# Keys and values of an attention stage as three products of rounded parts

### Which function is being tuned?

```python
q = (layernorm(x) @ Wq + bq)          # x: (128, 128, 256)
k = (ctx @ Wk + bk)                   # ctx: (128, 128, 256)
v = (ctx @ Wv + bv)                   # then split in 16 heads of 16
scores = einsum('bhqd,bhkd->bhqk', q, k) / 4 + rel_emb[:, i - j + 124]
x = x + einsum('bhqk,bhkd->bhqd', softmax(scores), v)
n = layernorm(x)
out = x + shared_ffn(n) + routed_ffn(n)   # 16 experts, top 128 of 1024 tokens each
```

### What was edited?

The context comes in by pairs of batches. ScalarE rounds a pair's context to its high part (`ctx_hi`), and GpSimd subtracts that from the context to get the low part (`ctx_lo`). The weights of K and V are split once at the start (`weights_hi`, `weights_lo`) and lie in buffers that the FFN uses later. `project_k` makes one half of the heads' columns for both batches of a pair, so one call stands in each round, and `project_v` makes V for one batch; both are three products per chunk. K has half of the `low` bank of `o_ps` as its place and no longer shares `front` with Q. The normalisation of the input goes from VectorE to GpSimd, and the first inverse roots are made for a pair at once. The loops go by eight batches, there are eight input buffers, and the order of work in `body` of TensorE, VectorE and GpSimd changes as shown.

```diff
 def batches(eng, body):
 
-
-
-    for b in range(-5, 8):
-        body(b, b % 4)
-    with eng.Fori(2, B // 4 - 2) as i:
-        for s in range(4):
-            body(4 * i + s, s)
+    for b in range(-7, 8):
+        body(b, b % 8)
+    with eng.Fori(1, B // 8 - 1) as i:
+        for s in range(8):
+            body(8 * i + s, s)
     for b in range(B - 8, B + 3):
-        body(b, b % 4)
...
+        xt = [sb(f"xt{s}", [P, D]) for s in range(8)]
...
+        ct = [sb(f"ct{k}", [P, DC, 2, S]) for k in range(2)]
         wq_s = sb("wq_s", [P, DC, D])
-        wk_s = sb("wk_s", [P, DC, D])
-        wv_s = sb("wv_s", [P, DC, D])
...
+            def first_roots(b, s):
+                k = s // 2 % 2
+                pool.wait_ge(stats1, b + 2)
+                pool.tensor_tensor(rs1[k][:, :, 1], mv1[k][:, :, 1], epsc[:, :], ALU.add).then_inc(eps1, 1)
+                pool.wait_ge(eps1, pair(b, s) + 1)
+                pool.tensor_tensor(rs1[k][:, :, 0], rs1[k][:, :, 1], ppow[:, :], ALU.pow).then_inc(rstd1, 1)
...
+            def norm_in(b, s):
+                k = s // 2 % 2
+                ready, used = count(pool, pair(b, s) + 1), count(pool, b - 1)
+                pool.wait_ge(par0, 4)
+                pool.wait_ge(rstd1, ready)
+                wait(pool, t_done, used)
+                pool.tensor_scalar(xn[s % 2][:, :], xt[s % 8][:, :], mv1[k][:, s % 2, 0:1], rs1[k][:, s % 2, 0:1],
+                                   ALU.subtract, ALU.mult).then_inc(xn_done, 1)
+
+            def ctx_lo(b, s):
+                ready, used = count(pool, pair(b, s) + 1), count(pool, b - 6)
+                pool.wait_ge(par0, 4)
+                pool.wait_ge(chi_done, ready)
+                wait(pool, v_done, used)
+                pool.tensor_tensor(c_lo[s // 2 % 4], ct[s // 2 % 2][:, :, :, :], c_hi[s // 2 % 4].bitcast(fp32),
+                                   ALU.subtract).then_inc(clo_done, 1)
...
             def body(b, s):
-                if live(b - 1):
-                    residual(b - 1, s - 1)
-                if live(b + 4):
-                    inverse_root(b + 4, s + 4, stats1, mv1, rs1, eps1, rstd1)
                 if live(b + 3):
-                    keep_residual(b + 3, s + 3)
-                if live(b - 1):
-                    inverse_root(b - 1, s - 1, stats2, mv2, rs2, eps2, rstd2)
-                    second_norm(b - 1, s - 1)
+                    norm_in(b + 3, s + 3)
+                if s % 2 == 0:
+                    if live(b - 1):
+                        residual(b - 1, s - 1)
+                    if live(b + 4):
+                        first_roots(b + 4, s + 4)
+                    if live(b - 1):
+                        inverse_root(b - 1, s - 1, stats2, mv2, rs2, eps2, rstd2)
+                        second_norm(b - 1, s - 1)
+                else:
+                    if live(b + 2):
+                        keep_residual(b + 2, s + 2)
+                    if live(b - 1):
+                        residual(b - 1, s - 1)
+                    if live(b + 3):
+                        keep_residual(b + 3, s + 3)
+                    if live(b - 1):
+                        inverse_root(b - 1, s - 1, stats2, mv2, rs2, eps2, rstd2)
+                        second_norm(b - 1, s - 1)
+                    if live(b + 5) and not (isinstance(b, int) and b == -5):
+                        ctx_lo(b + 5, s + 5)
...
-            def project(w, src, o):
+            def project_q(b, s):
+                pe.wait_ge(xT_done, b + 1)
+                if isinstance(b, int) and b == 0:
+                    pe.wait_ge(wq_ld, 16)
                 for m in range(DC):
                     for c in range(DC):
-                        last = pe.matmul(front[:, o + m, :], w[:, c, m * P:(m + 1) * P], src[:, c, :],
+                        last = pe.matmul(front[:, m, :], wq_s[:, c, m * P:(m + 1) * P], xT[s % 2][:, c, :],
                                          start=c == 0, stop=c == DC - 1)
-                return last
-
-            def project_qk(b, s):
-                pe.wait_ge(xT_done, b + 1)
-                if isinstance(b, int) and b == 0:
-                    project(wq_s, xT[0], 0).then_inc(qk_done, 1)
-                    return
-                pe.wait_ge(c_ld[s % 4], 16 * rounds(b, s, 4))
-                project(wq_s, xT[s % 2], 0)
-                project(wk_s, ct[s % 4], DC).then_inc(qk_done, 1)
-
-            def first_keys():
-                pe.wait_ge(c_ld[0], 16)
-                pe.wait_ge(wqk_ld, 16 * 2)
-                project(wk_s, ct[0], DC)
+                last.then_inc(q_done, 1)
+
+            def project_k(h, s):
+
+                m = s % 2
+                if isinstance(h, int) and h == 0:
+                    pe.wait_ge(wlo_done, 1)
+                pe.wait_ge(clo_done, pair(h, s) + 1)
+                wait(pe, ke_done, h)
+                wait(pe, oT_done, h - 3)
+                parts = [(w, x, c) for c in range(DC) for w, x in ((wk_hi, c_hi), (wk_hi, c_lo), (wk_lo, c_hi))]
+                for n, (w, x, c) in enumerate(parts):
+                    last = pe.matmul(k_ps, w[:, c, m * P:(m + 1) * P], x[s // 2 % 4][:, c, :, :],
+                                     start=n == 0, stop=n == len(parts) - 1)
+                last.then_inc(k_done, 1)
 
...
+                    pe.wait_ge(wlo_done, 2)
+                pe.wait_ge(clo_done, pair(b, s) + 1)
+                parts = [(x, w, c) for c in range(DC) for x, w in ((c_hi, wv_hi), (c_hi, wv_lo), (c_lo, wv_hi))]
+                for n, (x, w, c) in enumerate(parts):
+                    last = pe.matmul(v_ps, x[s // 2 % 4][:, c, s % 2, :], w[:, c, :],
+                                     start=n == 0, stop=n == len(parts) - 1)
                 last.then_inc(v_done, 1)
...
             def weigh_values(b, s):
                 pe.wait_ge(v1_done, b + 1)
                 wait(pe, oT_done, b)
+                pe.wait_ge(ke_done, b + 4 if below(b, B - 3) else B)
...
                 if live(b + 2):
                     transposes(b + 2, s + 2)
                 if live(b):
                     probs_T(b, s, 0)
+                    probs_T(b, s, 1)
                 if live(b - 1):
                     weigh_values(b - 1, s - 1)
-                if live(b):
-                    probs_T(b, s, 1)
                 if live(b + 2):
-                    project_qk(b + 2, s + 2)
+                    project_q(b + 2, s + 2)
                 if live(b - 1):
                     outputs_back(b - 1, s - 1)
-                if s == 2 and live(b - 3) and below(b, B):
+                if s % 4 == 2 and live(b - 3) and below(b, B):
                     logits(b - 3)
                 if live(b + 1):
                     project_v(b + 1, s + 1)
+                if live(b + 3):
+                    project_k(b + 3, s + 3)
+                if live(b):
+                    probs_T(b, s, 2)
                 if live(b - 2) and below(b, B + 1):
                     rows_T(b - 2, s - 2)
                 if live(b):
                     probs_T(b, s, 3)
-                    probs_T(b, s, 2)
...
+            def first_ctx_hi():
+                act.wait_ge(c_ld[0], 16)
+                act.activation(c_hi[0], ct[0][:, :, :, :], ACT.Copy).then_inc(chi_done, 1)
+
+            def ctx_hi(b, s):
+                act.wait_ge(c_ld[s // 2 % 2], 16 * rounds(b, s, 4))
+                wait(act, v_done, b - 6)
+                act.activation(c_hi[s // 2 % 4], ct[s // 2 % 2][:, :, :, :], ACT.Copy).then_inc(chi_done, 1)
+
+            def weights_hi(hi, src, ld):
+                act.wait_ge(ld, 16)
+                act.activation(hi, src, ACT.Copy).then_inc(whi_done, 1)
...
+                if s % 2 == 0 and live(b + 6) and not (isinstance(b, int) and b == -6):
+                    ctx_hi(b + 6, s + 6)
...
-            def queries_and_keys(b, s):
-                dve.wait_ge(qk_done, b + 1)
-                wait(dve, s_done, b - 1)
-                if isinstance(b, int) and b == 0:
+                dve.wait_ge(x_ld[s % 8], 16 * rounds(b, s, 8))
+                wait(dve, xn_done, b - 3)
+                dve.bn_stats(st1[s % 2][:, :], xt[s % 8][:, :]).then_inc(var1, 1)
+                ready = count(dve, b + 1)
+                dve.wait_ge(v1_made, 5)
+                dve.wait_ge(var1, ready)
+                dve.bn_aggr(mv1[s // 2 % 2][:, s % 2, :], st1[s % 2][:, :]).then_inc(stats1, 1)
+
+            def queries(b, s):
+                dve.wait_ge(q_done, b + 1)
+                wait(dve, s_done, b - 3)
+                dve.scalar_tensor_tensor(qk[s // 2 % 2][:, s % 2, :, 0, :], front[:, 0:DC, :], scale[:, 0:1],
+                                         bq_neg[:, :].rearrange("p (c o) -> p c o", o=1).to_broadcast([P, DC, P]),
+                                         ALU.mult, ALU.add).then_inc(qT_done, 1)
+
+            def keys(h, s):
+                m = s % 2
+                dve.wait_ge(k_done, h + 1)
+                wait(dve, s_done, h - m - 2)
```

(153 more changed lines are left out.)

6 lines of the change are left out of this document (3 added, 3 removed).

### Where does the old version spend its time?

How to read it: one execution, slowest core, us unless ns; L and a number is a source line. 1 busy time by engine, 2 the same in 40 slices (tenths; PEclk the granted TensorE clock), 3 DMA queues, 4 the chain that set the end, 5 groups by cost and what they waited for, 6 DMA issues and landing times.

```text
span 2779.5 us, 68166 instructions
## 1 busy us (share of the span) xinstructions
PE 2714.8 (98%) x22036; PEld 2328.9 (84%) x22036; DVE 1872.0 (67%) x6920; ACT 1539.6 (55%) x3850; POOL 1238.7 (45%) x1435
## 2 busy tenths in 40 slices
PE   8999999999999999999999999999999999999998
PEld 6777777777777777888888888888888888888887
DVE  8999999999999998676444445555555555555553
ACT  6888888888888888433333333333333333333332
POOL 3444444444444444000000026666666666666664
PEclk9999999999999999999999999999999999999999
DMA  3222222222222222423322234444444444444433
GB/s 114 79 79 79 79 77 77 81 79 80 79 77 78 81 79 85 142 91 104 102 91 91 91 99 82 82 84 83 82 84 84 84 84 83 83 84 83 84 61 42
DMA packets 222833, 235.12 MB, mean 85 GB/s; under 512 B 22000, under 2 KB 201584, under 8 KB 222576
## 3 DMA queue, kind: packets, MB, share of 16 engines
q1 hardware_dynamic: 172720, 165.61, 18.9%
q0 software_dynamic: 49152, 67.14, 14.7%
q10 hardware_dynamic: 832, 0.53, 0.1%
HBM read 130.44 MB, written 102.76 MB: 84 GB/s over the span
## 4 chain that ended last, share of the span: by engine, by line
PE 80%; DVE 13%; issue 6%; DVEq 0%; POOL 0%; ACT 0%; DMA 0%; ACTq 0%; POOLq 0%
PE bank L1036 38%; PE high L1057 20%; PE high L395 7%; DVE sc L673 4%; PE bank L371 4%; PE low L414 3%; DVE qk L660 3%; PE low L336 2%; PE low L1021 2%; PE low L330 1%; PE high L405 1%; DVE att L687 1%; DVE xn L647 1%; DVE st L634 1%; DVE nmax L673 1%
## 5 line engine op out<-in xcount | busy, mean ns | idle before, releaser
L548 ACT ACTIVATE pr<-sc,nmax 128x128 f32<-128x128 f32 x2048 | 651.5, 396 | 0.0
L1036 PE MATMUL bank<-xhi,whi 128*128 128x512 f32 x1536 | 605.3, 394 | 0.6 <-issue 0.5
L1036 PE MATMUL bank<-xhi,wlo 128*128 128x512 f32 x1536 | 598.3, 390 | 0.0
L1036 PE MATMUL bank<-xlo,whi 128*128 128x512 f32 x1536 | 597.9, 389 | 0.0
L980 POOL DMA_INDIRECT out<-yo,idx x256 | 423.1, 1653 | 304.7 <-DVE yo L1335 200.9
L673 DVE CUSTOM_DVE_ANT_0 sc<-bank,nbias 128x128 f32<-128x128 f32 x2048 | 460.4, 285 | 23.8 <-issue 17.7
L1146 ACT ACTIVATE nbias<-bank 128x512 f32<-128x512 f32 x384 | 229.0, 596 | 441.1 <-PE bank L1036 440.9
L960 POOL DMA_INDIRECT inp<-normed_rows,idx x256 | 279.7, 1092 | 428.4 <-DVE xlo L1296 315.0
L1317 DVE TENSOR_TENSOR hlo<-nbias,hhi 128x512 fp32r<-128x512 f32 x384 | 265.9, 693 | 270.2 <-ACT hhi L1152 270.2
L1152 ACT ACTIVATE hhi<-nbias 128x512 fp32r<-128x512 f32 x384 | 242.9, 632 | 360.6 <-DVE nbias L1310 360.5
L1057 PE MATMUL high<-whi,hlo 128*128 128x256 f32 x1520 | 430.1, 283 | 0.0
(11 more groups left out here) (105 smaller groups left out, 4097.3 us busy)
## 6 DMA issues: line engine op xcount, KB each, us to landing
xt<-in_x SPq DMA_DIRECT2D x128, 128.0 KB, 2.1
ct<-in_ctx SPq DMA_DIRECT2D x128, 128.0 KB, 2.1
x_rows<-x SPq DMA_DIRECT2D x128, 128.0 KB, 1.7
normed_rows<-x SPq DMA_DIRECT2D x128, 128.0 KB, 1.7
normed_rows_transposed<-x2T SPq DMA_DIRECT2D x128, 128.0 KB, 1.7
inp<-normed_rows_transposed SPq DMA_DIRECT2D x32, 512.0 KB, 5.2
res<-x_rows SPq DMA_DIRECT2D x32, 512.0 KB, 4.7
out<-yo SPq DMA_DIRECT2D x32, 512.0 KB, 3.3
```

The source lines that it names most:

```text
L548: act.activation(pr[s % 2][:, g, j, :], sc[s % 2][:, g, j, :], ACT.Exp, bias=nmax[s % 2][:, g, j:j + 1], scale=-1.0).then_inc(exp_done[g], 1)
L1036: last = pe.matmul(bank[:, :], w[k][ws][:, c * F + f * P:c * F + (f + 1) * P], x[s][:, c, :], start=m == 0, stop=m == len(parts) - 1)
```

### How long did it take before?

| | |
|---|---|
| time, median of 3 (lowest to highest) | 2780.99 us (2780.98 to 2781.53) |
| profiled execution: time, span | 2781.27 us, 2779.5 us |
| busy over the span | TensorE 2714.8 us (98%), VectorE 1872.0 (67%), ScalarE 1539.6 (55%), GpSimd 1238.7 (45%) |
| granted TensorE clock | 0.998 of full speed |
| GpSimd, one 128x256 tensor_scalar (second normalisation) | 1228 ns in the attention stage |
| GpSimd, one 128x256 tensor_tensor (residual) | 734 ns |
| VectorE, one 128x256 K eviction | 475 ns in the attention stage |

### What was expected?

TensorE was taken to set the pace in the attention stage. Savings of 0.32 + 0.21 = 0.53 us a batch, 68 us over 128 batches, less 26 us of new waits and 2 us of startup, gave 40 us: 2741 us, range 2702 to 2777.

### Faster or slower?

The kernel now needs 1.3% more time.

The changed kernel took 2819.65 us (median of 4, 2813.56 to 2821.72) against 2781.06 us before: a ratio of 1.0132, 95% interval 1.012 to 1.0145. The profiled execution took 2818.73 us.

What follows compares the result with a forecast made beforehand.

Steps and rivals of the forecast that it cites:

- The cheaper products: K and V on TensorE: twelve rounded products take 1.46 us instead of 1.78 for whole ones, removing 0.32 us a batch.
- The wait for the output's normalisation: TensorE waits 0.21 us a batch for VectorE's output normalisation; most of that should go.
- The new waits: ScalarE's rounding ahead of the exponentials and VectorE's K eviction just before the scores: 0.2 us a batch, 26 us.
- VectorE's two K evictions: On VectorE, the two K evictions keep their size while one normalisation of 0.41 us goes.
- The way to the other side: Rounding, exponentials, transposes and GpSimd's queue make TensorE wait 0.6 us more a batch: 2790 us; slower by over 0.2%: 0.09.

### Why was the prediction wrong?

**The cause of the loss.** The changed kernel took 2819.65 us instead of 2781.06 because its attention loop holds eight batches instead of four. At each of the 13 branches back the engines had to fetch the loop's start again; TensorE stopped for about 3.3 and 1.2 us and then ran at a granted clock of 0.50 of full speed for some microseconds. With the same kernel's loop written out on every engine the time was 2724.36 us: the branches back cost 95.3 us, 7.3 us each. The kernel before with nothing changed but a loop of eight took 2849.21 us against 2782.03.

**The step that failed.** The prediction added up what one round gains and loses (products, evictions, waits) and multiplied it by 128 batches. It had no term for the branch back between rounds, though the diff showed the loop's body doubling. The forecast was 2741 us, with a range of 2702 to 2777. The 95.3 us left out are more than twice the 40 us it forecast as the gain.

**How the 7.3 us come about.** TensorE does 96 matmuls and 96 weight loads in a round of the attention stage, as its timeline counts them: 768 instructions in four rounds, 1,536 in eight, with waits on top. With four rounds the trace shows no instruction transfer from 300 to 900 us; with eight it shows 75 on one queue and 91 on another. 600 us are 8.3 iterations of 72 us, so the first queue, the one that goes with TensorE's loop, brings 9 blocks of 1.23 MB / 75 = 16.4 KB in each. The stops of 3.29 and 1.21 us make 4.5 us of an iteration. The slow stretch behind them adds 0.86 us on the 32 products that weigh the values (1.87 instead of 1.01 us), 0.92 us on Q (2.01 instead of 1.09), and 0.88 us on seven transposes of probabilities (1.65 us, where four took 0.44 us before the stop, so 7 x 0.11 = 0.77): 2.7 us. Together 7.2 us of the 7.3.

The Trainium skill, "Runtime: NRT & Kernel Launch", section "Instruction fetch mechanics", says that instruction memory is refilled in blocks of 16 KiB by the sequencer's own queue, that running straight on is mostly hidden, and that a taken branch whose target is not in the current window has to wait for a fetch. The trace agrees on the blocks of TensorE's queue (16.4 KB; the second queue moves 0.75 MB / 91 = 8.2 KB at a time), on running straight on (the written-out kernel moved 60 of them from 300 to 900 us and had no wait over 1.0 us from 130 to 1050 us) and on the wait after the branch (3.3 us in the looped one). On the size of the window it doesn't. The same section gives TensorE room for 2,048 instructions and speaks of a window of two such blocks, each of 256 instructions; here a body estimated at 1,536 plus its waits was fetched anew each time, and one of 768 plus its waits, which is already more than two blocks, was not. The measurement decides.

**It isn't TensorE alone.** With only TensorE written out the kernel took 2776.62 us, with only TensorE looped 2806.94 us. In the first, ScalarE stopped 13 times for up to 2.3 us and VectorE 14 times for up to 3.2 us, and TensorE waited 40.3 us for the exponentials. The costs of 82.6 us (TensorE's loop) and 52.3 us (the others') overlap and come to 95.3.

**The cheaper products.** Predicted was 0.32 us a batch, 41 us in all: 1.78 us of whole products against 1.46 of rounded ones. Each size was a little off. In an ordinary round of the loop written out, K and V took 1.53 us as twelve rounded products and 1.73 us as whole products of the high parts, so 0.20 us a batch, 26 us in all. In the time 20.65 us came through: with whole products in their place the written-out kernel took 2745.01 us. Part of the difference turned into waits of TensorE, 7.7 us with whole products and 23.7 us with rounded ones from 130 to 1050 us. So this term came to half of what was forecast.

**The wait for the output's normalisation.** Predicted was that most of the 0.21 us a batch goes. It did: 17.2 us of such waits from 130 to 1050 us before, none listed after.

**The new waits.** Predicted were 0.2 us a batch for ScalarE's rounding and for K's eviction ahead of the scores. With the loop written out there are 23.7 us of waits from 130 to 1050 us, which at 8 us a round are 115 rounds: 0.2 us. The kernel before has 24.0 us in the same stretch (17.2 for the output's normalisation, 6.8 for VectorE's eviction of Q and K), so old and new waits about cancel, as forecast. VectorE's two K evictions, said to keep their size, went from 475 to 538 ns each. Of the new waits, one of 0.37 us ahead of the scores is put down to issue, but VectorE's eviction of K runs from 613.00 to 613.99 us and the scores start at 614.09, so I take it for a wait for that eviction; this is argued from the times and was not tried.

**What the terms were worth without the loop's.** Predicted was a gain of 40 us. With the loop written out the changed kernel is 57.7 us ahead of the kernel before, 54.4 us ahead of the kernel before written out (2778.8 us). 20.65 us of it are the products. The other 34 us or so come from the rest of the change, mainly the order of TensorE's work and the normalisation moved off VectorE; those two weren't taken apart. The sum had about nothing for them (0.21 us of waits gone against 0.2 us new). The traces point at V: in the kernel before, TensorE needed 1.17 us from V's start to the transposes of the outputs, which wait for VectorE's eviction of Q and K, and 0.86 us to its next work with the same whole products in the changed order. That 0.31 us a batch would be 40 us; it is read from two timelines and was not tried alone. So the 2724.36 us without the branch's cost lie inside the predicted range partly by luck: one term was half as large as forecast, and a gain that the sum did not have more than made up for it.

**The way to the other side.** The prediction named a chain of rounding, exponentials and transposes making TensorE wait 0.6 us in every batch. The time did end on the slower side, but not by that chain: with the loop written out, TensorE waited 10.1 us for the exponentials in those 115 rounds, under 0.1 us each.

### What carries over to other kernels?

When a change makes a loop's body longer, price the branch back apart from the round: compare the queue of instruction transfers inside the loop before and after, and look for waits put down to issue at the first work of the body. A period of buffers that forces the unrolling up (four slots of pairs, so eight batches) can cost more than the whole change brings: 95 us against some 55 us here, and writing the loop out on all engines at once gave the 95 us back. And sum the rounds between two branches by themselves, since a quicker round and a slower iteration can stand side by side in one trace.

### What was not expected of the hardware?

A stop of TensorE costs more than itself: after the 3.3 us the granted clock fell to 0.50, and the 2.7 us of slow work come on top of the 4.5 us of stops. How many branches back stop TensorE differs too: in the kernel before with a loop of eight, 10 of the 13 did. The stops of three engines (TensorE 3.3 us, VectorE up to 3.2 us, ScalarE up to 2.3 us) fall together, so that TensorE's covers the others'; looping them apart showed what each costs. And instructions are fetched during the FFN's loops as well, in the changed kernel with no wait of TensorE listed from 1200 us on. Two lines of that kernel's DMA view, 1700 to 2700 us (the kernel before moves 59 and 8):

```profile
q8 instruction: 59, 0.97, 0.4%
q14 instruction: 9, 0.07, 0.0%
```

Why the same transfers stay hidden there is open; its products are longer (226 ns from one to the next in the groups of 512 columns, 37% of 2816.9 us over 4608), which gives a fetch more time, but that wasn't tried.
